# Experts' weights split straight into SBUF, one quarter per tile of the expert stage

**Trace summary.** The page is one execution under the profiler, slowest core; times in us unless marked ns, Lnnn a source line. Parts: engine busy times, 40 slices in busy tenths (PEclk is TensorE's granted clock), DMA queues, the critical chain, the costliest instruction groups (busy, mean ns, idle before and its releaser), DMA issues.

```text
span 1374.4 us, 37786 instructions
## 1 busy us (share of the span) xinstructions
PE 1182.0 (86%) x14168; PEld 948.7 (69%) x14168; DVE 827.8 (60%) x1953; ACT 619.5 (45%) x1101; POOL 696.8 (51%) x646
## 2 busy tenths in 40 slices
PE   4677787878686979555989999999999999999996
PEld 2545554646454545334878888888888888888875
DVE  6789898889998987762434444444444444444432
ACT  3666675868685858232323323322332332233221
POOL 3328181727272736360556555555555555555542
PEclk9889797989897979667999999999999999999999
DMA  4105051515242414239854444454444444444430
GB/s 149 48 32 185 33 174 44 156 62 148 70 144 74 129 59 121 97 115 284 254 97 77 78 76 77 76 80 76 72 77 78 77 74 78 75 78 75 68 57 10
DMA packets 150984, 131.84 MB, mean 96 GB/s; under 512 B 88897, under 2 KB 139330, under 8 KB 149794
## 3 DMA queue, kind: packets, MB, share of 16 engines
q1 hardware_dynamic: 118530, 94.66, 24.3%
q0 software_dynamic: 32288, 34.78, 15.9%
HBM read 60.90 MB, written 51.69 MB: 82 GB/s over the span
## 4 chain that ended last, share of the span: by engine, by line
PE 67%; DVE 16%; issue 6%; ACT 5%; POOL 3%; DMA 2%; SPq 0%; DVEq 0%; ACTq 0%; POOLq 0%
PE bank L1007 26%; PE bank L991 25%; DVE area L1380 4%; PE bank L863 3%; PE bank L832 3%; PE bank L804 2%; PE bank L849 2%; PE bank L743 2%; DVE area L1282 1%; PE bank L889 1%; PE bank L768 1%; POOL slot_table L1100 1%; DMA area<-experts_split 1%; DVE area L1405 1%; DVE area L1371 1%
## 5 line engine op out<-in xcount | busy, mean ns | idle before, releaser
L991 PE MATMUL bank<-area 128*128 128x256 f16 (+1 forms) x3408 | 378.2, 269 | 23.3 <-DMA area<-xg 17.5
L1553 DVE TENSOR_SCALAR area<-area 128x512 f16<-128x512 f32 (+1 forms) x284 | 125.1, 440 | 420.7 <-ACT area L669 417.7
L991 PEld LDWEIGHTS bank<-area 128*128 x3408 | 325.8, 98 | 66.4 <-issue 25.5
L1007 PE MATMUL bank<-area 128*128 x3240 | 365.5, 273 | 5.0 <-DVE area L1555 5.0
L1007 PEld LDWEIGHTS bank<-area 128*128 128x128 f16 x3240 | 316.1, 98 | 43.1 <-issue 6.2
L1184 POOL DMA_INDIRECT out_dram<-area,mt x135 | 218.9, 1621 | 227.5 <-ACT area L679 195.8
L1100 POOL DMA_INDIRECT slot_table<-area x128 | 147.3, 1150 | 217.8 <-DVE dump_f L1359 177.6
L669 ACT ACTIVATE area<-bank 128x512 f32<-128x512 f32 (+1 forms) x284 | 163.6, 576 | 190.4 <-PE bank L991 189.1
L679 ACT ACTIVATE area<-bank,mt 128x256 f32<-128x256 f32 x135 | 57.0, 471 | 319.5 <-PE bank L1007 319.5
L1555 DVE SCALAR_TENSOR_TENSOR area<-area 128x512 f16<-128x512 f32 (+1 forms) x284 | 189.5, 667 | 9.8
L1177 POOL DMA_INDIRECT xg<-xn_split,mt x135 | 135.7, 1005 | 43.0 <-issue 40.5
(11 more groups left out here) (190 smaller groups left out, 1371.5 us busy)
## 6 DMA issues: line engine op xcount, KB each, us to landing
area<-in_w_dram SPq DMA_DIRECT2D x32, 512.0 KB, 6.0
experts_split<-area SPq DMA_DIRECT2D x32, 512.0 KB, 5.2
area<-experts_split SPq DMA_DIRECT2D x8, 2048.0 KB, 8.3
area<-in_x_dram SPq DMA_DIRECT2D x16, 512.0 KB, 7.6
xn_split<-area SPq DMA_DIRECT2D x16, 512.0 KB, 2.9
out_dram<-area SPq DMA_DIRECT2D x32, 256.0 KB
xg<-xn_split,mt POOLq DMA_INDIRECT x135, 2.9
area<-xg SPq DMA_TRANSPOSE x135
```

The lines of the kernel that those rows point to most:

```text
L991: mm = nc.tensor.matmul(big[j][:, i2 * n:(i2 + 1) * n], we[:, bass.ds(e * EXPERT + (k * 2048 + wl * 1024 + c * P), P)], moe_xT[t % XT][:, ...
L1007: mm = nc.tensor.matmul(yb[:, a * D:(a + 1) * D], hT[u % 2][:, c, hl, a * P:(a + 1) * P], we[:, bass.ds(e * EXPERT + off, D)], start=(c == ...
L1553: v.tensor_scalar(hi, h, H_SCALE, None, ALU.mult).then_inc(mh_step, 1)
```

**Old kernel.**

- median of 3 runs: 1361.44 us (1361.37 to 1367.51)
- profiled execution: 1376.05 us, its span 1374.4 us
- mean granted TensorE clock: 0.924 of full speed
- busy, share of the span: TensorE 86%, VectorE 60%, GpSimd 51%, ScalarE 45%
- chain that ended last: TensorE 67%, VectorE 16%, ScalarE 5%, GpSimd 3%, DMA 2%
- 310 to 390 us (first stage): TensorE busy 64.37, VectorE 72.92, ScalarE 59.44 us of 80, clock 0.94
- 700 to 900 us (expert stage): TensorE busy 200.00, VectorE 87.28, ScalarE 61.11 us of 200, clock 1.00
- one tile of 256 rows, expert stage: scalings of successive tiles start at 898.60, 909.08 and 919.56 us
- issue of one transpose on SyncE's queue: median 1.26 us, two for a tile of 256 rows

**Computes.**

```python
xn = _layernorm(x, axis=-1)
x = x + attention(xn, Wq, bq, Wk, bk, Wv, bv, Wo, bo, projection) + ffn(xn, router_w, w1, w2)
# attention: 16 heads of 16, relu features (64) of normalised q and k, linear attention, output projection
# ffn: 8 experts, each row goes to its top 2
probs = jax.nn.softmax(xf @ router_w.T, axis=-1)
k_probs, k_idx = jax.lax.top_k(probs, K)
...
buf = jnp.zeros((E, capacity, H), x.dtype).at[flat_e, slot].add(dispatched)
h = jax.nn.silu(jnp.einsum('ech,ehf->ecf', buf, w1))     # w1: 8 x 256 x 1024
out_buf = jnp.einsum('ecf,efh->ech', h, w2)              # w2: 8 x 1024 x 256
```

**Patch.** The DRAM tensor `experts_split`, its 32 stores and its 8 reloads are gone. ScalarE and VectorE write the split parts straight to their place in the SBUF area `we` that the expert stage reads. The two raw buffers get tensors of their own, since they now live on through the expert stage. Expert 0's four quarters are split in batches 0 to 3, one in each. Quarters 0 and 1 of expert 1 are loaded in that stage. The other experts' quarters (28 splits) are split at tiles 0 to 27 of the expert stage, one each: on ScalarE between the four silus of tile t and the scaling of tile t-1, on VectorE after the splits of tile t's silus. The raw load for the split at tile t stands on SyncE's queue behind the transposes for tile t+2.

```diff
-    wsplit = nc.dram_tensor("experts_split", [E, P, 4, 2, 1024], F16, kind="Internal").ap()
...
+        w_raw = [sb(f"w_raw{i}", [P, 1024], F32) for i in range(2)]
...
+        we_parts = we.rearrange("p (e c h n) -> p e c h n", e=E, c=4, h=2)
 
         def w_load(sp, e, c):
...
-            if c >= 2:
+            if e > 0 or c >= 2:
                 hold(sp, w_lo, e * 4 + c - 1)
             sp.dma_start(dst, src).then_inc(w_in[c % 2], 16)
-
-        def w_store(sp, e, c):
...
@@ sp_turn
-            w_store(sp, b, 0)
-            w_load(sp, b, 2)
-            w_store(sp, b, 1)
-            w_load(sp, b, 3)
             out_store(sp, b, 0)
             out_store(sp, b, 1)
-            w_store(sp, b, 2)
-            if body:
-                w_load(sp, b + 1, 0)
-            w_store(sp, b, 3)
-            if body:
-                w_load(sp, b + 1, 1)
             out_store(sp, b, 2)
             out_store(sp, b, 3)
+            if b < 4:
+                w_load(sp, (b + 2) // 4, (b + 2) % 4)
@@ block.sync
-            for n in range(2):
-                sp.wait_ge(w_out[n], 16 * 2 * (E - 1))
-            for e in range(E):
-                if e == 1:
-                    sp_turn(sp, B - 1, "tail")
...
-                sp.dma_start(we[:, e * EXPERT:(e + 1) * EXPERT],
-                             wsplit[e].rearrange("p c h n -> p (c h n)")).then_inc(experts_in, 16)
-                if e > 0:
-                    rows_turn(sp, e - 1)
-            sp.wait_ge(experts_in, 16 * E)
-            for t in range(E - 1, MT):
-                rows_turn(sp, t)
+            sp_turn(sp, B - 1, "tail")
+            for t in range(MT):
+                rows_turn(sp, t)
+                if 4 <= t < 4 * (E - 1) + 2:
+                    w_load(sp, (t - 2) // 4 + 1, (t - 2) % 4)
@@ w_high
-            nc.scalar.activation(w_st[c % 2][:, 0, :], w_raw[c % 2], ACT.Copy, scale=R_SCALE).then_inc(w_hi, 1)
+            nc.scalar.activation(we_parts[:, e, c, 0, :], w_raw[c % 2][:, :], ACT.Copy, scale=R_SCALE).then_inc(w_hi, 1)
@@ act_turn
-            w_high(act, b, 0, first)
-            w_high(act, b, 1, first)
...
-                w_high(act, b, 2)
...
-            w_high(act, b, 3)
+            if b < 4:
+                w_high(act, 0, b)
@@ block.scalar
-                act.wait_ge(w_out[n], 16 * 2 * E)
+                act.wait_ge(xs_stored[n], 16 * B)
 
             def group(g, first=False, last=False):
                 for u in range(LASTG if last else GRP):
                     silu(act, g * GRP + u, u, first and u == 0)
+                    if g * GRP + u < 4 * (E - 1):
+                        w_high(act, (g * GRP + u) // 4 + 1, u % 4)
                     if not (first and u == 0):
                         y_scale(act, g * GRP + u - 1, u - 1 + GRP, first and u <= 2)
@@ hidden, on TensorE
-            hold(pe, experts_in, e * 16 + 16)
+            hold(pe, w_lo, e * 4 + 4)
@@ dve_turn
-            w_low(dve, b, 0)
-            w_low(dve, b, 1)
...
-            w_low(dve, b, 2)
...
-            w_low(dve, b, 3)
+            if b < 4:
+                w_low(dve, 0, b)
@@ block.vector
                     hidden_split(dve, t, u)
+                    if t < 4 * (E - 1):
+                        w_low(dve, t // 4 + 1, t % 4)
```

More of the change, by code:

```diff
@@ L199, in moe_attention @@
         xg = sb("xg", [P, XR, 2, 2 * D], F16)
-        AREA = 16384 + 166528 + 3072
+        AREA = 169600
         EXPERT = 4 * 2 * 1024
         area = sb("area", [P, AREA // 4], F32)
+        w_raw = [sb(f"w_raw{i}", [P, 1024], F32) for i in range(2)]
         cursor = [EXPERT // 2]
@@ L253, in moe_attention @@
         bo_hl = osb[0][0:1, 1, :].bitcast(F16).rearrange("p (h n) -> p h n", h=2)
-        w_raw = [view([1024], F32) for _ in range(2)]
-        w_st = [view([2, 1024], F16) for _ in range(2)]
         bn = view([NT, 6], F32)
@@ L348, in moe_attention @@
         w_hi, w_lo = sem("w_hi"), sem("w_lo")
-        w_out = [sem(f"w_out{i}") for i in range(2)]
         dve_prep, dve_attn, dve_table = sem("dve_prep"), sem("dve_attn"), sem("dve_table")
         tab_found = sem("tab_found")
-        experts_in = sem("experts_in")
         meta_in = sem("meta_in")
@@ L396, in moe_attention @@
         w2_rows = w2.rearrange("e f d -> (e f) d")
-        ws_rows = wsplit.rearrange("e p c h n -> (e p) c (h n)")
+        we_parts = we.rearrange("p (e c h n) -> p e c h n", e=E, c=4, h=2)
         def w_load(sp, e, c):
@@ L402, in w_load @@
                 src = w1_rows[bass.ds(e * D + c * P, P), :]
-                dst = w_raw[c % 2]
+                dst = w_raw[c % 2][:, :]
             else:
@@ L406, in w_load @@
                 dst = w_raw[c % 2].rearrange("p (c d) -> p c d", c=4)
-            if c >= 2:
+            if e > 0 or c >= 2:
                 hold(sp, w_lo, e * 4 + c - 1)
             sp.dma_start(dst, src).then_inc(w_in[c % 2], 16)
-        def w_store(sp, e, c):
-            dst = ws_rows[bass.ds(e * P, P), c, :]
-            hold(sp, w_lo, e * 4 + c + 1)
-            sp.dma_start(dst, w_st[c % 2].rearrange("p h n -> p (h n)")).then_inc(w_out[c % 2], 16)
         def x_load(sp, b, half):
@@ L500, in _, with w_high @@
             sp_turn(sp, B - 2, "body", x_next=False)
-            for n in range(2):
-                sp.wait_ge(w_out[n], 16 * 2 * (E - 1))
-            for e in range(E):
-                if e == 1:
-                    sp_turn(sp, B - 1, "tail")
[L508 to L514, removed]
-                if e > 0:
-                    sp.wait_ge(experts_in, 16 * e)
-                sp.dma_start(we[:, e * EXPERT:(e + 1) * EXPERT],
-                             wsplit[e].rearrange("p c h n -> p (c h n)")).then_inc(experts_in, 16)
-                if e > 0:
-                    rows_turn(sp, e - 1)
-            sp.wait_ge(experts_in, 16 * E)
-            for t in range(E - 1, MT):
+            sp_turn(sp, B - 1, "tail")
+            for t in range(MT):
                 rows_turn(sp, t)
-        def w_high(act, e, c, first=False):
+                if 4 <= t < 4 * (E - 1) + 2:
+                    w_load(sp, (t - 2) // 4 + 1, (t - 2) % 4)
+        def w_high(act, e, c):
             hold(act, w_in[c % 2], (e * 2 + c // 2 + 1) * 16)
-            if not (first and c < 2):
-                hold(act, w_out[c % 2], (e * 2 + c // 2) * 16)
-            nc.scalar.activation(w_st[c % 2][:, 0, :], w_raw[c % 2], ACT.Copy, scale=R_SCALE).then_inc(w_hi, 1)
+            nc.scalar.activation(we_parts[:, e, c, 0, :], w_raw[c % 2][:, :], ACT.Copy, scale=R_SCALE).then_inc(w_hi, 1)
         def qk_read_half(act, b, half, n0=0, n1=4):
@@ L605, in oT_copy, with act_turn @@
                 nc.scalar.copy(oT[:, 2 * j:2 * j + 2], src).then_inc(attn_taken, 1)
-        def act_turn(act, b, phase, first=False):
+        def act_turn(act, b, phase):
             body = phase == "body"
@@ L706, in _ @@
             k_relu(act, 0, 1)
-            act_turn(act, 0, "body", first=True)
+            act_turn(act, 0, "body")
             for b in range(1, B - 1):
@@ L1273, in w_low @@
             dve.wait_ge(w_hi, e * 4 + c + 1)
-            v.scalar_tensor_tensor(w_st[c % 2][:, 1, :], w_raw[c % 2], R_SCALE, w_st[c % 2][:, 0, :],
+            v.scalar_tensor_tensor(we_parts[:, e, c, 1, :], w_raw[c % 2][:, :], R_SCALE, we_parts[:, e, c, 0, :],
                                    ALU.mult, ALU.subtract).then_inc(w_lo, 1)
@@ L1623, in group @@
                     hidden_split(dve, t, u)
+                    if t < 4 * (E - 1):
+                        w_low(dve, t // 4 + 1, t % 4)
             for n in range(2):
                 dve.wait_ge(out_stored[n], 16 * 2 * B)
-                dve.wait_ge(w_out[n], 16 * 2 * E)
+                dve.wait_ge(xs_stored[n], 16 * B)
             for g in range(NG - 1):
```

**Outcome.** Run time went up by 10.6%.

| | before | after |
|---|---|---|
| median | 1367.33 us (1361.37 to 1369.22, 10 runs) | 1511.0 us (1506.46 to 1514.61, 10 runs) |
| ratio | | 1.1056, 95% interval 1.1036 to 1.1077 |
| span of the profiled execution | 1374.4 us | 1511.4 us |

The changed kernel is 10.6% slower. The profiled execution of before took 1376.05 us, 8.7 above its median, and that of the changed kernel 1513.05 us, 2.1 above its own, so the spans of the two traces differ by less (137.0 us) than the medians (143.7 us).

What follows compares the result with a forecast made beforehand. It took VectorE to bound the first stage and a loop through ScalarE, GpSimd and the loads, instead of TensorE, the expert stage: 1361 + 237 - 40 = 1558 us, range 1500 to 1615.

Steps and rivals of the forecast that it cites:

- this ring: Expert stage: split t, scaling t-1, add, gather t+3, transposes, next load, split t+1; about 19 us a lap, taken as 20.
- Its other way: Expert stage: loads land before ScalarE reaches the splits, only the gains stay, about 1322 us; chance of faster 0.05.
- the savings: First stage and change to the expert stage: 20 us each from removed split work and reloads, 40 us in all.
- The lap: Expert stage: one tile takes 20 us against the present 10.5, 9.5 us more for 25 tiles, 237 us.
- The load: Expert stage: the raw weights' transfer on SyncE's queue takes 6.0 us of the time per tile.
- descriptors behind those of the transposes and for a lower clock: Expert stage: queued raw-load descriptors and a possibly lower TensorE clock raise about 19 us per tile to 20.
- The other links: Expert stage, per tile: split 1.1, scale 0.84, handover 0.3, adds 3.9, gathers 1.3 and 2.9, two transposes 2.5 us.
- The first wait: Start of the expert stage: the first raw load lands some 13 us late, mostly hidden in TensorE's lead.
- The savings of the first stage: Until about 600 us: 28 splits of 1.24 us leave VectorE, 35 us, of which 20 on the path.
- The handover: Between first and expert stage: two reloads of split weights, 8.3 us each, go; about 17 us, 20 with what follows.

**Why the prediction was right, and where its terms were off.**

**The main cause.** In the changed kernel the split of a quarter of weights stands on ScalarE ahead of the scaling of tile t-1, and its raw load stands on SyncE's queue behind the transposes of tile t+2. That closes a ring: split, scaling, add to the output, gather, transposes, load, next split. The links show as waits: between 600 and 1100 us ScalarE waited 353 us for the raw loads, GpSimd 260 us for the scalings, and SyncE's queue 393 us for the gathers. One lap handles one tile and took 17.44 us on average, where TensorE needs 10.48 us; 25 laps make 174 us. With the load behind the transposes of tile t+1 instead, the kernel took 1337.2 us instead of 1511.0, 174 us less. With the load left where it was and only the scaling put ahead of the split, it took 1337.5 us, although ScalarE still waited 142 us in all for 26 late loads: a lap then spans two tiles and fits under TensorE's time, and TensorE was busy all of the 480 us from 620 to 1100. With a second load of 512 KB ahead of each in the changed kernel, it took 1551.4 us (one execution), 1.50 us more in each lap.

**The direction and the mechanism of the loss were right.** The prediction named this ring link by link from the rows of before, where no such wait was yet to be seen, and forecast 1558 us (1500 to 1615) for a kernel that took 1511.0, against 1367.3 before. Its other way, that the loads would come in time and leave only the savings, did not happen; with the load one tile earlier it did, at 1337 us where 1322 was told (1361 less 40; the median of before is now 1367, and the savings were 31).

**The lap was taken too long: 20 us, measured 17.44.** This alone made the forecast 64 us too high (25 times 2.56), and two smaller things took some of it back: the savings were taken 9 us too large on the medians (40 told, 31 measured: 1368.6 before and 1337.2 with the ring opened), and the sum started from 1361 us where ten executions of before have a median of 1367. That leaves the 47 us between forecast and result, to about 2 us. Two terms of the lap failed. The load was taken at 6.0 us, the median of a stage in which it shared the DMA queue with stores of 512 KB; in the expert stage it landed in 3.6 us, and split to split it took 3.72. The page "DMA: Bandwidth & Descriptors" of the Trainium skill, section "Anatomy of one DMA — SWDGE (gpsimd) path", has 2.0 us plus the bytes over 436 GB/s for one DMA of GpSimd's kind; by it 512 KB would take 3.2 us, an estimate, and the 3.6 measured here, on SyncE's queue, is nearer to that than to 6.0. And 1.2 us were added for descriptors behind those of the transposes and for a lower clock. Neither showed in the lap: the load landed in 3.6 us right behind two transposes, and TensorE, at a mean granted clock of 0.85 between 650 and 1072 us, still stood idle ahead of the hidden matmuls in 25 laps, 4.8 us each on average, so the clock did not set the lap. The other links were told within 0.4 us each, together 0.7 us too short: the adds 3.9 for 4.24, the transposes 2.5 for 2.89.

**The first wait was rightly left out.** The prediction held that the first late load, some 13 us, mostly hides in TensorE's lead. ScalarE waited 10.5 us for it, and the scaling of tile 1 came 6.8 us late; but the scalings of tiles 27 and 28, with no split ahead any more, made up 6.1 us. The stage from the first scaling to that of tile 28 took 468.1 us, 174.7 more than 28 tiles of 10.48, and 25 laps account for 174 of them.

**The savings of the first stage: right in size by the traces, wrong in what carried them.** The first stage was told to gain 20 us, as the part of 35 us of VectorE's work that lay on the path. The traces have 20.2: the low half of the last batch's attention output starts at 577.41 us instead of 597.66. But with VectorE's 28 operations put back and the load one tile earlier the kernel took 1345.0 us, 8 more than 1337.2, and with ScalarE's 28 put back as well 1345.3. In those two traces the same operation starts at 580.92 and 582.47 us, against 574.56 to 577.41 in the four traces without them. So about 8 us came through the engines' work, and this is the step that failed: not 20 of VectorE's 35 us lay on the path. The rest left together with the stores and loads: from 70 to 550 us the DMA engines' mean busy share fell from 0.33 to 0.15, and loads of x landed in 5.9 us instead of 8.1. By which wait that reached the end of the stage was not tried and stays open.

**The handover** was told to gain 20 us, with both reloads gone. The first hidden matmul starts at 602.46 us instead of 632.38, 29.9 earlier, of which 20.2 belong to the first stage, and the first scaling 31.9 earlier. So some 12 us were gained up to there: the reloads went, but the transposes of tile 0 are now issued behind the last store and take 7 us to TensorE's start. A further 5.6 us followed. In the trace of before the two gathers issued at 683.8 and 685.1 us, just behind the last 2 MB reload (680.86 us), took 6.4 and 7.0 us to land, where the median is 2.9; the transposes waited 10.7 us for them, and two scalings stood 16.1 us apart. That the reload slowed them is read from this one trace and was not tried.

By the traces the savings are then 20.2 + 11.7 + 5.6 = 37.5 us, close to the 40 told; by the medians they are 31. The profiled execution of before took 8.7 us more than its median, and one trace does not show in which stage. So which of the two savings was taken too large stays open.

**What to carry to other kernels.**

When work that waits for a transfer is moved into a pipelined stage, follow the transfer back to what lets it be issued; if that leads through the same engine's later work, it is a ring, its length in time divided by the tiles that it spans is the least period of the stage, and every excess over the old period is paid per tile. Here one step of distance opened the ring: the load issued one tile earlier, or the work that the others wait for put ahead of the wait. The page "DMA: Bandwidth & Descriptors" of the Trainium skill says under "Rules for kernel authors" to issue a DMA early and wait on its semaphore late; here the traces agree, one tile earlier being worth 174 us, and a wait of 142 us being free where the scaling no longer stood behind it.

**What was not expected.**

- A wait's releaser can mislead. TensorE's idle time in the slow stretch is put down to VectorE's split (120.2 us), but with the scaling ahead of the split VectorE still waits 138.3 us for ScalarE's half of the splits and TensorE's wait is gone. By the kernel's code those matmuls wait for ScalarE's silu of the tile before, which ends within 0.1 us of it (the first of four that start at 812.76 and last 2.06 in all, where the split on VectorE ends at 813.40).
- Putting 34.5 us of work back on VectorE, which was busy 409 of 480 us in that stretch, cost about 8 us, and 29.3 us more on ScalarE cost nothing that could be measured.
